# First causal attention: the low and high parts of q and k are stacked and spread by DMA, and the shifted scores run as 512-column products

**Profiler page.** One profiled execution on the slowest core, in us unless ns is written; L12 is line 12 of the kernel. 1 busy time (PEld: TensorE's weight loads), 2 busy tenths in 40 slices (PEclk: granted clock), 3 DMA queues, 4 the chain that ended last, 5 costly groups with the idle time before them and its releaser, 6 DMA issues. The chain is left out here.

```text
span 1779.8 us, 41363 instructions
## 1 busy us (share of the span) xinstructions
PE 1528.3 (86%) x12817; PEld 1366.0 (77%) x12818; DVE 1199.5 (67%) x3178; ACT 856.4 (48%) x1823; POOL 935.2 (53%) x1124
## 2 busy tenths in 40 slices
PE   5359999999999999799998265994599999996999
PEld 5337777777777676799998264773599999996999
DVE  6267677777767675566665766552488888884777
ACT  6116666666666566466664243552344444441222
POOL 4147877878787785255555104777244444442110
PEclk9999999999999999899999557997799999998999
DMA  8910000000000000688885551221566666642322
GB/s 265 253 49 24 23 24 18 27 18 21 24 21 24 18 22 7 214 251 246 250 252 161 190 192 52 86 86 59 197 220 214 214 216 216 216 167 80 89 80 62
DMA packets 122456, 215.61 MB, mean 121 GB/s; under 512 B 16624, under 2 KB 85744, under 8 KB 122272
## 3 DMA queue, kind: packets, MB, share of 16 engines
q1 hardware_dynamic: 96384, 146.80, 26.9%
q0 software_dynamic: 26016, 68.16, 12.0%
HBM read 140.02 MB, written 49.71 MB: 107 GB/s over the span
## 5 line engine op out<-in xcount | busy, mean ns | idle before, releaser
L772 POOL DMA_INDIRECT rows_out<-experts_y,experts_target x282 | 292.0, 1035 | 336.7 <-DVE experts_y L724 181.2
L801 POOL DMA_INDIRECT rows_in<-xn,routing_slot x256 | 253.5, 990 | 139.1 <-issue 74.3
L1178 DVE TENSOR_REDUCE att_maxima<-att_bank_s 128x2 f32<-128x512 f32 (+1 forms) x384 | 249.4, 684 | 52.9 <-PE att_bank_s L949 48.3
L593 PE MATMUL experts_y_ps<-experts_pack,experts_hT 128*128 128x128 f32 x2256 | 274.6, 275 | 0.0
L593 PEld LDWEIGHTS experts_y_ps<-experts_pack,experts_hT 128*128 128x128 f32 x2256 | 264.3, 192 | 0.0
L582 PE MATMUL experts_hid_ps<-experts_x_high,experts_w_high 128*128 128x256 f32 x844 | 252.0, 299 | 0.0
L582 PE MATMUL experts_hid_ps<-experts_x_high,experts_w_low 128*128 128x256 f32 x844 | 240.0, 284 | 0.0
L582 PE MATMUL experts_hid_ps<-experts_x_low,experts_w_high 128*128 128x256 f32 x844 | 239.8, 284 | 0.0
L1104 ACT ACTIVATE att_probs_a<-att_bank_a 128x512 f32<-128x512 f32 x256 | 152.9, 597 | 129.1 <-PE att_bank_a L980 128.9
L1248 POOL TENSOR_SCALAR att_k_member<-att_k_rows,const 128x512 fp32r<-128x512 f32 x256 | 173.4, 690 | 61.0 <-ACT att_k_rows L1096 59.7
L636 ACT ACTIVATE experts_silu<-experts_hid_ps 128x512 f32<-128x512 f32 x140 | 83.8, 599 | 178.1 <-PE experts_hid_ps L582 178.1
(11 more groups left out here) (174 smaller groups left out, 3532.3 us busy)
## 6 DMA issues: line engine op xcount, KB each, us to landing
experts_pack<-in_packs SPq DMA_DIRECT2D x70, 768.0 KB
experts_pack<-in_packs SPq DMA_DIRECT2D x71, 578.0 KB
experts_tok<-rows_in SPq DMA_DIRECT2D x141, 132.0 KB
rows_in<-zero POOLq DMA_DIRECT2D x9, 1056.0 KB, 15.3
xn<-route_xn_now SPq DMA_DIRECT2D x16, 512.0 KB, 5.2
xnT<-route_xnT_now SPq DMA_DIRECT2D x16, 512.0 KB, 5.3
att_xT<-xnT SPq DMA_DIRECT2D x64, 128.0 KB, 2.0
route_got<-rows_out POOLq DMA_DIRECT2D x8, 1024.0 KB, 6.6
```

The costliest lines, as they stand in the source:

```text
L593: last = nc.tensor.matmul(y_ps[j % 2][:, s, :], hT[j % 2][:, c, s * P:(s + 1) * P], wp(j)[:, o + c * D:o + (c + 1) * D], start=(c == 0), s ...
L772: nc.gpsimd.indirect_dma_start(rows_out, at, y[j % NY][:, s, :], None).then_inc(y_out[j % NY], 16)
L801: nc.gpsimd.indirect_dma_start(rows, at, xn[:, t, :], None).then_inc(scattered, 16)
L1178: nc.vector.reduce_max(maxima[:, t, h:h + len(members)], bank_s[u % 2][:].rearrange("p (m k) -> p m k", m=len(members)), AX.X).then_inc(ma ...
```

**Timings so far.**

| what | value |
|---|---|
| median of 3 runs | 1781.87 us (1779.57 to 1782.66) |
| span of the profiled execution | 1779.8 us |
| PE busy in the span | 1528.3 us (86%) |
| DVE, ACT, POOL busy in the span | 1199.5, 856.4, 935.2 us |
| PE, DVE, ACT, POOL busy from 300 to 400 us | 96.84, 73.31, 61.79, 78.52 us |
| granted clock and DMA share from 300 to 400 us | 1.00, 0.07 |

**Reference program.**

```python
def _L0_attn_ref(encodings, attn_W, attn_b, out_W, out_b):   # 32 x 256 x 128, H = 16 heads of HS = 8
    qkv = encodings @ attn_W + attn_b
    q, k, v = ...                                            # per head
    scores = jnp.einsum('bhki,bhqi->bhkq', k, q) / math.sqrt(HS)
    mask = jnp.arange(n)[:, None] <= jnp.arange(n)[None, :]
    scores = jnp.where(mask, scores, jnp.float32(NEG_INF))
    prob = jax.nn.softmax(scores, axis=2)
    combined = jnp.einsum('bhkq,bhkl->bhql', prob, v)
    return combined.transpose(0, 2, 1, 3).reshape(b, n, d) @ out_W + out_b
xn = _layernorm(x)
x = x + _L0_attn_ref(xn, ...) + _L0_ffn_ref(xn, ...)         # a mixture of 8 experts, top 2
xn = _layernorm(x)
x = x + _L1_attn_ref(xn, ...) + _L1_ffn_ref(xn, ...)         # one-head attention; 7 experts and a shared one
```

**Change tried.** The selector products, the copies of their results out of PSUM and the mask multiplications go. VectorE rounds q and k to the high part in one instruction, and GpSimd subtracts it in another. The SyncE queue then stores the parts to a DRAM buffer (four DMAs, 768 KB for a sequence), reads them back stacked as dense rows (two DMAs, 768 KB), and copies each member's 24 rows into a tensor that is zero elsewhere, for keys and for queries (sixteen DMAs, 768 KB). The transposed scores take the dense keys as the stationary operand and the spread queries as the moving one: 12 products of 512 columns in place of 32 of 256 columns. The maxima are two rows in place of eight and are put in place by one more DMA. The second exponential works on 512 columns. v's copy moves to ScalarE, the addition to x to GpSimd, and the bias of v is folded into that of the output once. There are three banks for the scores, two for the shifted scores, and the orders of the steps are new. There is one k_member where there were two.

```diff
...
-        high, low = (sb(n, [P, 2, SEQ], F32R) for n in ("high", "low"))
-        q_rows = [sb(f"q_rows{i}", [P, HG, SEQ], F32R) for i in range(2)]
-        k_rows = sb("k_rows", [P, HG, SEQ])
-        k_member = [sb(f"k_member{i}", [P, HG, HM, SEQ], F32R) for i in range(2)]
+        parts = sb("parts", [P, 2, 2, SEQ], F32R)
+        q_dense = [sb(f"q_dense{i}", [P, HG, SEQ], F32R) for i in range(2)]
+        k_dense = [sb(f"k_dense{i}", [P, HG, SEQ], F32R) for i in range(4)]
+        q_member, k_member = (sb(n, [P, HM, HG, SEQ], F32R) for n in ("q_member", "k_member"))
...
+        bank_s = [pb(f"bank_s{i}", [P, 512]) for i in range(3)]
+        bank_t = [pb(f"bank_t{i}", [P, 512]) for i in range(2)]
+        bank_p, bank_w, bank_o = pb("bank_p", [P, 512]), pb("bank_w", [P, 2, SEQ]), pb("bank_o", [P, 512])
...
-                    wait(pe, max_ready, UNITS * s + (u - 1))
-                    bank = bank_s[u % 2][:].rearrange("p (m k) -> p m k", m=len(members))
-                    nc.tensor.matmul(bank, q_rows[p][:, g, t * P:(t + 1) * P],
-                                     k_member[p][:, g, members[0]:members[-1] + 1, 0:(t + 1) * P],
+                    if u == 0:
+                        pe.wait_ge(dense_in, 32 * s + 32)
+                    if u % HALF == 0:
+                        pe.wait_ge(k_member_in[u // HALF], 64 * s + 64)
+                    wait(pe, max_ready, UNITS * s + (u - 2))
+                    bank = bank_s[u % 3][:].rearrange("p (m k) -> p m k", m=len(members))
+                    nc.tensor.matmul(bank, q_dense[n % 2][0:S_ROWS, g, t * P:(t + 1) * P],
+                                     k_member[0:S_ROWS, members[0]:members[-1] + 1, g, 0:(t + 1) * P],
...
+            def turn_maxima(s):
                 pe.wait_ge(minus_ready, 2 * s + 2)
-                if "A" in stages:
...
-            def shifted(s, p, g, pair):
-                n = 2 * g + pair
-                if n == 0:
-                    pe.wait_ge(rows_ready, 2 * s + 1)
-                if n == 4:
-                    pe.wait_ge(rows_ready, 2 * s + 2)
-                wait(pe, exp_a, 8 * s + n - 1)
-                for k in range(2):
-                    last = nc.tensor.matmul(bank_a[pair][:, k, :], k_member[p][:, g, 2 * pair + k, 0:P], q_rows[p][:, g, :],
-                                            start=(k == 0), stop=(k == 1), skip_group_check=True)
-                last.then_inc(a_ready, 1)
-                wait(pe, exp_b, 8 * s + n)
-                for k in range(2):
-                    last = nc.tensor.matmul(bank_b[:, k, :], k_member[p][:, g, 2 * pair + k, P:2 * P], q_rows[p][:, g, :],
-                                            start=(k == 0), stop=(k == 1), skip_group_check=True)
-                last.then_inc(b_ready, 1)
...
+            def shifted(s, n, first, end):
+                for u in range(first, end):
+                    g, place = u // 3, u % 3
+                    if u == 0:
+                        pe.wait_ge(max_in, 16 * s + 16)
+                    if u % HALF == 0:
+                        pe.wait_ge(q_member_in[u // HALF], 64 * s + 64)
+                    wait(pe, exp_done, UNITS * s + (u - 1))
+                    if place < 2:
+                        keys, queries = k_dense[n % 4][0:T_ROWS, g, 0:P], q_member[0:T_ROWS, 2 * place:2 * place + 2, g, :]
+                    else:
+                        keys, queries = k_dense[n % 4][0:T_ROWS, g, P:2 * P], q_member[0:T_ROWS, :, g, P:2 * P]
+                    nc.tensor.matmul(bank_t[u % 2][:].rearrange("p (m q) -> p m q", m=2 if place < 2 else HM), keys, queries,
+                                     start=True, stop=True, skip_group_check=True).then_inc(t_ready, 1)
...
+                if C: weigh(c, n - 2, 2)
+                if C: shifted(c, n - 2, 10, 12)
+                if B: turn_maxima(b)
+                if C: weigh(c, n - 2, 3)
...
+            def store_parts(s, n):
+                sp.wait_ge(halves, s + 1)
+                for which, (one, two) in enumerate(((2, 0), (0, 1))):
+                    stored = stacks[n % 2, which, :, :, :]
+                    sp.dma_start(stored[:, two:two + 2, :], parts[:, which, :, :].bitcast(F32)).then_inc(stored_parts, 16)
+                    sp.dma_start(stored[:, one, :], parts[:, which, 0, :].bitcast(F32)).then_inc(stored_parts, 16)
+            def load_stacks(s, n):
+                sp.wait_ge(stored_parts, 64 * s + 64)
+                wait(sp, s_ready, UNITS * (s - 1))
+                for h in range(2):
+                    wait(sp, q_member_in[h], 64 * (s - 1))
+                for dense, which in ((k_dense[n % 4], 1), (q_dense[n % 2], 0)):
+                    rows = stacks[n % 2, which, :, :, :].rearrange("(g r) c q -> (r c) g q", g=HG)
+                    sp.dma_start(dense[0:S_ROWS, :, :].bitcast(F32), rows).then_inc(dense_in, 16)
+            def spread(member, dense, h, semaphore):
+                for m in range(HM):
+                    rows, groups = slice(m * MEMBER_ROWS, (m + 1) * MEMBER_ROWS), slice(2 * h, 2 * h + 2)
+                    sp.dma_start(member[rows, m, groups, :].bitcast(F32), dense[rows, groups, :].bitcast(F32)).then_inc(semaphore, 16)
+            def spread_keys(s, n, h):
+                if h == 0:
+                    sp.wait_ge(dense_in, 32 * s + 32)
+                wait(sp, s_ready, UNITS * s - HALF + HALF * h)
+                spread(k_member, k_dense[n % 4], h, k_member_in[h])
+            def spread_queries(s, n, h):
+                wait(sp, t_ready, UNITS * s - HALF + HALF * h)
+                spread(q_member, q_dense[n % 2], h, q_member_in[h])
+            def place_maxima(s):
+                sp.wait_ge(max_kept, s + 1)
+                wait(sp, t_ready, UNITS * s)
+                to = q_member[S_ROWS:T_ROWS, :, :, :].bitcast(F32).rearrange("a m g q -> a (m g) q")
+                sp.dma_start(to, max_rows[:]).then_inc(max_in, 16)
+            def step(t, n, stages):
+                a, b = t, t - 1
+                if "A" in stages: store_parts(a, n)
+                if "A" in stages: load_stacks(a, n)
+                if "B" in stages: spread_queries(b, n - 1, 0)
+                if "A" in stages: spread_keys(a, n, 0)
+                if "B" in stages:
+                    sp.wait_ge(v_filled, b + 1)
+                    if "A" in stages and not (isinstance(t, int) and t + 1 >= BATCH):
+                        load(a + 1, (n + 1) % 2)
+                if "A" in stages: spread_keys(a, n, 1)
+                if "B" in stages: spread_queries(b, n - 1, 1)
+                if "B" in stages: place_maxima(b)
...
-            def keep_k(s, half):
-                act.wait_ge(stack_k, 2 * s + half + 1)
-                wait(act, k_ready, 2 * HM * s - HM + HM * half)
-                nc.scalar.activation(k_rows[:, 2 * half:2 * half + 2, :], bank_m[1][:].rearrange("p (g q) -> p g q", g=2),
-                                     ACT.Identity, bias=const[:, C_RM + HM:C_RM + HM + 1]).then_inc(k_kept, 1)
...
+            def exponentials(s, first, end):
+                for u in range(first, end):
+                    g, place = u // 3, u % 3
+                    act.wait_ge(t_ready, UNITS * s + u + 1)
+                    if place == 0:
+                        wait(act, weighed, 4 * s + (g - 1))
+                    into = probs_a[g % 2][:, 2 * place:2 * place + 2, :] if place < 2 else probs_b[g % 2][:]
+                    nc.scalar.activation(into, bank_t[u % 2][:].rearrange("p (m q) -> p m q", m=2 if place < 2 else HM), ACT.Exp,
+                                         scale=HS ** -0.5).then_inc(exp_done, 1)
+            def keep_maxima(s):
+                act.wait_ge(max_turned, s + 1)
+                wait(act, max_in, 16 * s)
+                nc.scalar.activation(max_rows[:], bank_p[0:2 * H, 0:SEQ], ACT.Copy).then_inc(max_kept, 1)
             def keep_oT(s, half):
...
-            def split(s, which):
-                dve.wait_ge(qk_biased, 2 * s + which + 1)
-                wait(dve, (stack_q, stack_k)[which], 2 * s)
-                nc.vector.tensor_copy(high[:, which, :], full[:, which, :]).then_inc(high_set, 1)
-                dve.wait_ge(high_set, 2 * s + which + 1)
-                nc.vector.tensor_tensor(low[:, which, :], full[:, which, :], high[:, which, :].bitcast(F32),
-                                        ALU.subtract).then_inc(halves, 1)
-            def keep_q(s, p, half):
-                dve.wait_ge(stack_q, 2 * s + half + 1)
-                wait(dve, b_ready, 8 * s - 12 + 4 * half)
-                nc.vector.tensor_copy(q_rows[p][:, 2 * half:2 * half + 2, :],
-                                      bank_m[0][:].rearrange("p (g q) -> p g q", g=2)).then_inc(q_ready, 1)
...
+            def round_high(s):
+                dve.wait_ge(qk_biased, 2 * s + 2)
+                wait(dve, stored_parts, 64 * s)
+                nc.vector.tensor_copy(parts[:, :, 0, :], full[:]).then_inc(high_set, 1)
...
```

(171 more changed lines are left out.)

193 lines of the change are left out of this document (66 added, 127 removed).

**Estimate beforehand.** TensorE bounds the first attention before; afterwards one sequence's way through DRAM, 16.2 us, limits a step. 1782 - 59 (31 full steps falling from 18.2 to about 16.3 us) + 12 (filling, clearing) = 1735 us, range 1680 to 1800 us.

**Effect.** Change in run time: +10.4%.

| kernel | median | ratio to the kernel before (95% interval) |
|---|---|---|
| before | 1782.17 us | |
| changed | 1968.95 us (1965.78 to 1971.26) | 1.1044 (1.1028 to 1.1059) |

The change makes the kernel 187 us slower. The first and the last score of the first attention start at 114.0 and 694.9 us of the span before, at 130.7 and 875.1 us after. So 163.5 us of the 189.6 us between the two spans are lost in the attention's steps (18.2 us each before, some 23.3 after), 16.7 us ahead of its first score, and 9.4 us behind its last one.

The account below looks back on a forecast made before the run.

Parts of the forecast that it names:

- a step would fall from 18.2 to 16.3 us: First attention: each step shortens from 18.2 to about 16.3 us; 31 full steps save 59 us.
- The sum for the new way through DRAM: One sequence, from projection at a step's head to keys for the next step's first score: 16.2 us, the new limit.
- a fixed 1.6 us for each stage and bytes at 307 GB/s: DMA queue: 146.8 MB in 26.9% of 1779.8 us gives 307 GB/s; 128 KB landed in 2.0 us, about 1.6 fixed.
- 0.6 for issue and the first score: Way through DRAM: issue and the first score together take 0.6 us of the 16.2 us.
- 4.3 were forecast: Way up to the first store: 1.0 us projection, 1.0 bias, 2.3 rounding and subtracting with their queues.
- storing (4.2): Way through DRAM: storing 768 KB takes 4.2 us.
- reading back, with query copies issued in between (4.2): Way through DRAM: reading the stored 768 KB back takes 4.2 us.
- 14.2 us of own work in a step: TensorE alone, after selector, shifted-product and maxima-turning savings, would need some 14.2 us a step.
- 1 us of waits for the last masks: Step's end: last weighing waits for two exponentials and a causal mask, giving back about 1 us, so 15.2 us.
- The 16 selector products: TensorE: removing them, at 0.14 us each, is worth about 2.2 us a step.
- small rows would transfer half again as slowly: Strongest way to a slower kernel: small-row DMAs take half again as long, chain 20 us, 1850 us; chance of slower 0.20.
- The 12 us for filling and clearing: Whole kernel: filling the pipeline and clearing the member tensors cost about 12 us.

**Why the prediction was wrong.**

**The main cause.** The prediction said that a step would fall from 18.2 to 16.3 us and the kernel would take 1735 us. A step takes 23.3 us and the kernel 1969 us, since the SyncE queue is held by the issues of many small DMAs. Each of the sixteen small copies of a step holds it for 0.71 us, all 23 DMAs for 15.7 us, and the copy of the maxima stands in it behind eight of the small ones. So TensorE's first shifted product of a step (the scores taken again, less the maxima) waits for it. With the same bytes in eight copies the kernel took 1857 us (one run); with only the maxima's copy moved ahead of those eight, 1886 us; with half the bytes in as many copies, 1984 us; without GpSimd's causal masks, for which TensorE also waits, 1981 us.

**The failed step: the issues were sized at 0.6 us.** The sum for the new way through DRAM held a fixed 1.6 us for each stage and bytes at 307 GB/s, and "0.6 for issue and the first score" together. The trace before has issues of this queue too, as here two loads of 128 KB in a row:

```profile
99.42 1.16 SPq L1071 DMA_DIRECT2D att_xT<-xnT  x2
```

At their 0.58 us each, 23 issues would have been 13.3 us of a step of 16.3 us (an estimate), enough to ask where each of them stands in the queue. The measured price is 0.32 to 0.48 us for each of the six large DMAs, 0.55 and 0.68 us for two others, and 0.71 us for each small one, that is 15.7 us a step, where the sum names 0.6 us and has at most one issue more in the fixed part of each stage. The Trainium skill, page "DMA: Bandwidth & Descriptors", section "Issuing engines are not separate DMA queues", says that the time a sequencer takes to initiate a DMA is usually small beside the DMA itself; for copies of 48 KB this trace does not agree, and the measurement decides: the issue takes 0.71 us, where 48 KB at 307 GB/s are 0.16 us, though the landing, 2.4 us for the maxima, is longer than either. The same section says that issuing from several engines saves just this time, which was not tried here.

**The wrong loop.** The prediction followed one sequence from its projection to the next step's first score, 16.2 us. Its sum was nearly met: with the copies halved in number and the masks left out, a step that waits for its keys shows 16.8 us. In part that is luck, as the stages miss both ways: 4.7 us up to the first store where 4.3 were forecast, 3.5 for storing (4.2), 5.6 for reading back, with query copies issued in between (4.2), and 2.9 from the first key copy to the score (3.5). But in the changed kernel another way closes a step: first shifted product, the query copies that six of these release, the rest of the queue's issues, the maxima's copy, next first shifted product, 6.5 + 14.0 + 2.4 = 22.9 us in the step read here, with 13.3 us of the 14.0 as bare issues. Nine of 17 steps close so; in the other eight the queue comes late from its stores, behind GpSimd's subtraction, and then runs through the same issues to the maxima's copy. The sum had neither. Its mark in a trace is a wait for a small DMA whose source was ready 5 us ahead of its issue.

**The price of the waits in TensorE's clock was no term of the sum.** The kernel before ran at a granted clock of 1.00, the changed one at 0.83. In 12 of 17 steps of the changed kernel the clock has fallen by the projection, behind the waits at the end of a step, as here:

```profile
432.00:434.00 2.00, 0.89 (x12) 0.43 (x16) 0.00 (x0) 0.50 (x2) 1.84 (x3) 0.63 0.36 95
434.00:436.00 2.00, 2.00 (x15) 1.15 (x8) 0.16 (x1) 0.60 (x1) 1.14 (x2) 0.50 0.44 108
436.00:438.00 2.00, 2.00 (x7) 1.28 (x6) 0.53 (x1) 0.46 (x2) 0.00 (x0) 0.50 0.35 91
```

Between 434 and 438 us TensorE is busy all the time, at 0.50 of 2.4 GHz, and the projection takes 1.91 us in place of 1.02. In other steps the clock falls behind a longer wait for the maxima, as from 464 to 470 us (0.50) behind one of 5.59 us. In the kernel with eight copies, needless products put into TensorE's two waits for the masks, of together 2.5 us, kept the clock at 1.00 and took the time from 1857 to 1821 us. So there waits of 2.5 us a step cost another 1.1 us (35 us in 32 steps). The Trainium skill, page "TensorE: Matmul & The Clock Gate", section "HAM oscillation — how this bites in real kernels", describes a loop whose waits bring the clock down again in every round. The trace of the kernel with eight copies agrees in most of its steps, and its waits, of 0.99 and 1.53 us, are for GpSimd's masks.

**What TensorE saves was nearly right, its waits were not.** The prediction gave it 14.2 us of own work in a step, and 1 us of waits for the last masks. In the kernel with eight copies and needless products in TensorE's waits, a step lasts 474.95 - 456.54 = 18.4 us at full clock; less 1.15 and 1.59 us from the start of each row of needless products to the weighing behind it, and less 0.53 and 0.16 us of waits, that is 15.0 us. So about 0.8 us less is saved than forecast. Two terms of the forecast account for it. First the selector products in the kernel before, then a shifted product and the score behind it in the changed one:

```profile
410.90 0.28 PE L922 MATMUL att_bank_m<-att_high,att_select 128*128 128x256 f32 x1
411.02 0.28 PE L922 MATMUL att_bank_m<-att_low,att_select 128*128 128x256 f32 x1
```

```profile
425.14 0.47 PE L971 MATMUL att_bank_t<-att_q_member,att_k_dense 98*128 98x512 f32 x1
425.45 0.40 PE L938 MATMUL att_bank_s<-att_k_member,att_q_dense 96*128 96x512 f32 x1
```

The 16 selector products follow each other by 0.12 us, not 0.14, and were worth 1.9 us, not 2.2. The 12 shifted products stand 0.31 us apart from what follows, 3.7 us in all, where the forecast had 3.0; twice its own 0.14 us would already have been 3.4. The waits for the masks are 0.99 and 1.53 us, 2.5 us in place of 1, as there are two of them and the prediction saw only the last. With 15.0 + 2.5 = 17.5 us at full clock TensorE alone would have needed more than the 16.3 us of the forecast, even with a free queue (an estimate).

**What was forecast for the slower side** was that small rows would transfer half again as slowly, with 1850 us. The kernel did become slower, but not through its transfers: with half the bytes in as many copies it took 1984 us. The 76.6 MB that the change adds took 299 us of the DMA engines' time (39.5% of 1969.4 us less 26.9% of 1779.8 us), 256 GB/s where the forecast had 307, so 1.2 times as long and not 1.5.

**What is left.** Even with half as many copies and a full clock the kernel took 1821 us beside 1785 us, so the price of the issues is not the whole of the miss. Its profiled span is 41.7 us longer than that of the kernel before. Of these, 18.4 us lie ahead of the first score (132.4 us of the span in place of 114.0), 18.7 in the steps (599.6 us from first to last score in place of 580.9) and 4.6 behind them.

**The 12 us for filling and clearing were 26 us in the changed kernel.** Ahead of its first score it loses 16.7 us: the first projection starts at 109.80 us in place of 103.06, behind VectorE's clearing of the wide tensors, and its score comes 20.9 us behind it in place of 10.9, since the first sequence has to go through DRAM before anything overlaps with it. Behind its last score it loses another 9.4 us: the last output projection starts 29.5 us behind it (904.59 us), in the kernel before 19.8 us (714.76 us), as the last two sequences meet the waits for masks and maxima too.

**What to carry to other kernels.**

When DMAs take over work from engines, count the issues of a queue as well as bytes and landing: number of DMAs times their time on the queue, against the length of the step, and then look for the small urgent one that stands behind the many that are not urgent. In every trace here the queue issues its DMAs in program order, so the place of one DMA of 32 KB was worth 83 us here. A wait that TensorE meets in every step is also to be priced with the slower clock behind it, here 1.1 us for 2.5 us of waits. And a way that fits into a step by its sum can still miss it: look for each loop from one step to the next, through the queue's order too.

**What was not expected of the hardware.**

The time of an issue does not follow its bytes. A copy within SBUF of 24 rows, 48 KB, holds the queue for 0.714 us; the same copy with half the bytes 0.779 us; one of 48 rows, 96 KB, 0.591 us; a store of 128 or 256 KB to DRAM 0.34 to 0.46 us and a load of 384 KB 0.32 to 0.48 us. The copy of the maxima, 32 KB, takes 0.68 us. What makes the small ones dear was not separated. By the Trainium skill, page "DMA: Bandwidth & Descriptors", section "Why a DMA increments its semaphore by 16 and not by 1", a copy runs on the largest number of engines up to 16 that divides its outer sizes, and the sequencer adds the rest of the semaphore's count itself; that would be 12 engines for 24 rows and 16 for 48. That the copy of 24 rows takes longer than that of 48 agrees with it. But by the same reckoning the maxima's copy, into two rows, would run on 2 engines and leave most to add, and it takes less than the copy of 24 rows; and the 0.065 us that half the bytes added are not explained by it. No run here shows that it is the reason.
